# One product fewer in the last down-projection chunk, and 71 instead of 72 expert tiles, in a mixture-of-experts kernel

**Profiler page.** The page is one execution under the profiler, slowest core; times in us unless marked ns, Lnnn a source line. Parts: engine busy times, 40 slices in busy tenths (PEclk is TensorE's granted clock), DMA queues, the critical chain, the costliest instruction groups (busy, mean ns, idle before and its releaser), DMA issues.

```text
span 1380.5 us, 39775 instructions
## 1 busy us (share of the span) xinstructions
PE 1219.3 (88%) x14648; PEld 1125.7 (82%) x14649; DVE 821.9 (60%) x2217; ACT 440.9 (32%) x805; POOL 586.8 (43%) x694
## 2 busy tenths in 40 slices
PE   5989989999999999999985449999999999999930
PEld 3878978888889888897874449999999999999920
DVE  5676877977879687787775533333333333333337
ACT  2443434434344343344432112222222222222200
POOL 3444446355653566544633140142250441507645
PEclk9999989999999999999986569999999999999965
DMA  4410030030030300402004221312122121214338
GB/s 161 137 52 2 3 100 33 2 104 28 31 103 2 101 32 2 131 2 86 32 3 143 92 71 36 102 38 101 38 101 101 35 100 40 95 38 131 97 100 268
DMA packets 70208, 99.14 MB, mean 72 GB/s; under 512 B 6544, under 2 KB 62496, under 8 KB 68816
## 3 DMA queue, kind: packets, MB, share of 16 engines
q1 hardware_dynamic: 51472, 58.25, 13.2%
q0 software_dynamic: 8256, 29.76, 6.4%
q10 hardware_dynamic: 10368, 9.44, 2.0%
HBM read 60.55 MB, written 36.88 MB: 71 GB/s over the span
## 4 chain that ended last, share of the span: by engine, by line
PE 74%; DVE 11%; POOL 6%; issue 4%; DMA 2%; ACT 1%; SPq 1%; DVEq 0%; POOLq 0%; ACTq 0%
PE pM L1227 11%; PE pA L938 11%; PE pA L1214 10%; PE pS L1214 10%; PE pA L955 9%; PE pY L1028 5%; PE pM L1069 5%; PE pS L960 3%; PE pY L1238 3%; DVE AT L1343 2%; POOL h L556 2%; PE pM L1059 1%; PE pM L1194 1%; PE pM L1088 1%; DVE x_sb L1289 1%
## 5 line engine op out<-in xcount | busy, mean ns | idle before, releaser
L674 ACT ACTIVATE work<-pA 128x512 f32<-128x512 f32 x224 | 132.0, 596 | 237.5 <-PE pA L938 123.2
L1715 DVE TENSOR_TENSOR YT<-pS,YT 128x704 f32<-128x704 f32 x72 | 64.2, 892 | 199.9 <-ACT YT L880 199.9
L938 PE MATMUL pA<-hT_h,big 128*128 128x512 f32 x512 | 171.4, 401 | 2.5 <-ACT work L674 1.1
L1227 PE MATMUL pM<-big,hT_h 128*128 x864 | 160.9, 286 | 6.4 <-issue 4.4
L1214 PE MATMUL pA<-big,hC_h 128*128 x576 | 147.4, 338 | 1.1 <-DVE hC_l L1702 1.1
L1227 PEld LDWEIGHTS pM<-big,hT_h 128*128 128x128 f32 x864 | 135.2, 189 | 12.5 <-issue 10.3
L1214 PE MATMUL pS<-big,hC_h 128*128 x576 | 138.9, 323 | 0.0
L1343 DVE STREAM_TRANSPOSE AT<-sm 32x256 f32<-32x256 f32 x256 | 111.1, 434 | 46.5 <-PE pY L1028 40.5
L880 ACT ACTIVATE YT<-pA 128x704 f32<-128x704 f32 x72 | 54.7, 760 | 210.1 <-PE pS L1214 210.1
L1227 PE MATMUL pM<-big,hT_l 128*128 x432 | 121.7, 282 | 0.0
L938 PEld LDWEIGHTS pA<-hT_h,big 128*128 128x128 f32 x512 | 96.8, 189 | 28.9 <-issue 3.1
(11 more groups left out here) (221 smaller groups left out, 2973.0 us busy)
## 6 DMA issues: line engine op xcount, KB each, us to landing
expert_rows<-zrow SPq DMA_DIRECT2D x8, 1152.0 KB, 6.8
YT<-dispatched_rows SPq DMA_DIRECT2D x72, 128.0 KB, 2.1
expert_rows<-YT ACTq DMA_DIRECT2D x72, 128.0 KB, 1.7
work<-w POOLq DMA_DIRECT2D x6, 1408.0 KB, 7.2
x_sb<-x SPq DMA_DIRECT2D x8, 512.0 KB, 7.5
xr<-x SPq DMA_DIRECT2D x8, 512.0 KB, 8.1
rows<-mod_rows SPq DMA_DIRECT2D x8, 512.0 KB, 8.7
x_after_attention<-x SPq DMA_DIRECT2D x8, 512.0 KB, 3.1
```

The lines of the kernel that those rows point to most:

```text
L674: nc.scalar.activation(dst, src, ACT.Copy).then_inc(s_pe, 1)
L938: last = mm(pA[:, (KD + 7 * g + i) % 2, :], still, moving, start=(k == 0 and m == 0), stop=(k == KD - 1 and m == 2))
L1227: last = mm(pXY[:, 1, 0:D], still, moving, start=(c == 0 and m == 0), stop=(c == FC - 1 and m == 2))
L1715: v.tensor_tensor(hh[:, :, :], p13[1][:, :, 0:FF // 2], gg[:, :, :], ALU.mult).then_inc(s_mu, 1)
```

**Old kernel.**

| what | value |
|---|---|
| median of 3 runs | 1383.28 us (1381.05 to 1384.68) |
| profiled execution, its time and span | 1382.14 us, 1380.5 us |
| TensorE busy in the span | 1219.3 us (88%) |
| TensorE, VectorE busy in 1100 to 1200 us | 99.23 us, 37.80 us |
| granted clock of TensorE, 900 to 1300 us | 1.00 |
| waits put down to "issue" before weight loads of L1227, 850 to 1322 us | 9.8 us in 13 |
| hand-over from ScalarE to VectorE in one tile | 0.04 us (L880 ends at 1016.08, L1715 starts at 1016.12) |
| last store of expert rows has landed | 1326.24 us |

**Computes.**

```python
# xt: 4096 x 256, E = 8 experts, F = 704, D = 256, TOP_K = 2
scores = jax.nn.softmax(xt @ router_w, axis=-1)
expert_weights, expert_idx = jax.lax.top_k(scores, TOP_K)
h = jax.nn.gelu(jnp.einsum('td,edf->tef', xt, w1), approximate=False) * jnp.einsum('td,edf->tef', xt, v1)
y = jnp.einsum('tef,efd->ted', h, w2)
yk = jnp.take_along_axis(y, expert_idx[:, :, None], axis=1)
out = jnp.sum(expert_weights[:, :, None] * yk, axis=1) + bias
```

**Change tried.** The hidden rows' columns 704 to 767, zeros before, now hold a copy of columns 640 to 703, written by a small VectorE instruction ahead of the big multiply of each tile. So the last chunk has its 64 hidden units twice. The high weights of that chunk hold the high part in partitions 0 to 63 and the low part in partitions 64 to 127. One product of the high rows with them gives high by high and high by low together; a second, of 64 rows, gives low by high. That is 17 products instead of 18. For it the last 64 weight rows are loaded twice, and GpSimd (VectorE for expert 0) subtracts their second copy in place; the low part is then made for five chunks instead of six. Separately, every engine's tile loop runs over 71 tiles (`RUN`) instead of 72, and the counts of stores are adapted.

```diff
+RUN = 71
 ...
     def load_weights(eng, e, arrived):
 ...
-            eng.dma_start(w2_raw[0:FTAIL, 5 * D:6 * D], src[5 * P:FF, :]).then_inc(arrived, 16)
+            for half in range(2):
+                eng.dma_start(w2_raw[half * FTAIL:(half + 1) * FTAIL, 5 * D:6 * D],
+                              src[5 * P:FF, :]).then_inc(arrived, 16)
 ...
     # GpSimd, low_weights (experts 1 to 7)
                 low(w13_l, w13_raw, w13_h, s_wl)
-                low(w2_l, w2_raw, w2_h, s_wl)
+                pool.wait_ge(s_disp, 16 * BATCH * TOPK * TT)
+                pool.wait_ge(s_wl, 2 * e + 1)
+                nc.gpsimd.tensor_tensor(w2_h[FTAIL:P, 5 * D:6 * D], w2_raw[FTAIL:P, 5 * D:6 * D],
+                                        f32(w2_h)[FTAIL:P, 5 * D:6 * D], ALU.subtract).then_inc(s_wt, 1)
+                pool.wait_ge(s_wt, e)
+                low(w2_l[:, 0:5 * D], w2_raw[:, 0:5 * D], w2_h[:, 0:5 * D], s_wl)
 ...
     # VectorE, first_expert_low (expert 0)
-                v.tensor_tensor(w2_l, w2_raw, f32(w2_h), ALU.subtract).then_inc(s_wl, 1)
+                v.tensor_tensor(w2_h[FTAIL:P, 5 * D:6 * D], w2_raw[FTAIL:P, 5 * D:6 * D],
+                                f32(w2_h)[FTAIL:P, 5 * D:6 * D], ALU.subtract)
+                v.tensor_tensor(w2_l[:, 0:5 * D], w2_raw[:, 0:5 * D], f32(w2_h)[:, 0:5 * D],
+                                ALU.subtract).then_inc(s_wl, 1)
 ...
     # TensorE, down
-                    for m, (still, moving) in enumerate(parts(rows_c, w)):
+                    pairs = parts(rows_c, w)
+                    if c == FC - 1:
+                        pairs = ((rows_c[0], w[0]), (rows_c[1][0:FTAIL, :], w[0][0:FTAIL, :]))
+                    for m, (still, moving) in enumerate(pairs):
                         last = mm(pXY[:, 1, 0:D], still, moving,
-                                  start=(c == 0 and m == 0), stop=(c == FC - 1 and m == 2))
+                                  start=(c == 0 and m == 0), stop=(c == FC - 1 and m == 1))
 ...
     # TensorE, end of the tile loop (the loop itself covers tiles 4 to 69, as before)
-            tile(TILES - 2, 0, TILES // 2 - 1)
-            tile(TILES - 1, 1, TILES // 2 - 1, more=False)
-            down(TILES - 2)
-            hidden_transposed(TILES - 1)
-            down(TILES - 1)
+            tile(RUN - 1, 0, RUN // 2, more=False)
+            down(RUN - 2)
+            hidden_transposed(RUN - 1)
+            down(RUN - 1)
 ...
     # VectorE, gated
                 dve.wait_ge(s_gl, j + 1)
                 dve.wait_ge(s_m1, j + 1)
                 if some(j):
                     dve.wait_ge(s_th, j)
+                v.tensor_tensor(hh_flat[:, FF:FC * P], p13[1][:, 1, FF // 2 - FTAIL:FF // 2],
+                                gg[:, 1, FF // 2 - FTAIL:FF // 2], ALU.mult)
                 v.tensor_tensor(hh[:, :, :], p13[1][:, :, 0:FF // 2], gg[:, :, :], ALU.mult).then_inc(s_mu, 1)
```

More of the change, by code:

```diff
@@ L295, in build @@
         s_win, s_win2 = sem("s_win"), sem("s_win2")
+        s_wt = sem("s_wt")
         s_xh, s_hdh = sem("s_xh"), sem("s_hdh")
@@ L447, in _ @@
             load_rows(1, 1)
-            with sp.Fori(0, TILES // 2 - 1) as pair:
+            with sp.Fori(0, RUN // 2 - 1) as pair:
                 for n in range(2):
@@ L451, in _ @@
                     load_rows(pair * 2 + (n + 2), n)
+            sp.wait_ge(s_tx, RUN - 2)
+            load_rows(RUN - 1, 0)
             sp.wait_ge(s_plan, 1)
@@ L627, in weights @@
                 load_weights(pool, e, s_win2)
-                pool.wait_ge(s_win2, 48 * e - 48)
+                pool.wait_ge(s_win2, 64 * e - 64)
                 high(w13_h, w13_raw, s_wh)
@@ L639, in _ @@
             pool.wait_ge(s_wl, 2 * EXPERTS)
-            stores = pool.value_load(stores_i[0:1, 1:2], min_val=16, max_val=8 * TILES)
+            stores = [pool.value_load(stores_i[0:1, n:n + 1], min_val=16, max_val=8 * (RUN + 1 - 2 * n)) for n in range(2)]
             pool.wait_ge(s_yst[0], 16)
             for n in range(2):
-                pool.wait_ge(s_yst[n], stores)
+                pool.wait_ge(s_yst[n], stores[n])
+            pool.wait_ge(s_yst[0], 16)
             def gather(dst, which, b, arrived):
@@ L659, in _ @@
             for n in range(2):
-                pool.wait_ge(s_yst[n], 8 * TILES)
+                pool.wait_ge(s_yst[n], 8 * (RUN + 1 - 2 * n))
             for b in range(BATCH):
@@ L823, in group2 @@
                 if tail(b) and not head(b):
-                    act.wait_ge(s_win, 48)
+                    act.wait_ge(s_win, 64)
                     high_weights(0)
@@ L860, in _ @@
             over_batches(act, body)
-            act.wait_ge(s_win, 96)
+            act.wait_ge(s_win, 128)
             high_weights(1)
@@ L890, in _ @@
             tile(1, 1, True)
-            with act.Fori(1, TILES // 2 - 1) as pair:
+            with act.Fori(1, RUN // 2) as pair:
                 tile(pair * 2, 0, True)
                 tile(pair * 2 + 1, 1, True)
-            tile(TILES - 2, 0, True)
-            tile(TILES - 1, 1, False)
-            store_rows(TILES - 1, 1)
+            tile(RUN - 1, 0, False)
+            store_rows(RUN - 1, 0)
         @block.tensor
@@ L1693, in result_rows @@
                 did(v.tensor_scalar(stores_i[:, 0:1], cumf[:, EXPERTS - 2:EXPERTS - 1], 1.5, 0.5, ALU.add, ALU.mult))
-                v.tensor_scalar(stores_i[:, 1:2], stores_i[:, 0:1], 16.0, None, ALU.mult).then_inc(s_plan, 1)
+                did(v.tensor_scalar(stores_i[:, 1:2], stores_i[:, 0:1], float(RUN // 2), 16.0, ALU.min, ALU.mult))
+                v.tensor_scalar(stores_i[:, 0:1], stores_i[:, 0:1], 16.0, None, ALU.mult).then_inc(s_plan, 1)
             def take_rows(j, n):
@@ L1738, in _ @@
             tiles(0)
-            with dve.Fori(1, TILES // 2 - 1) as pair:
+            with dve.Fori(1, RUN // 2 - 1) as pair:
                 tiles(pair)
[L1741 to L1744, removed]
+            take_rows(RUN - 1, 0)
+            gated(RUN - 2)
+            result(RUN - 3, 0, RUN // 2 - 1)
+            hidden_low(RUN - 2)
+            gated(RUN - 1)
+            result(RUN - 2, 1, RUN // 2 - 1)
+            hidden_low(RUN - 1)
+            result(RUN - 1, 0, RUN // 2)
             def finish(b, n):
```

**After the run.** The edit cost 0.53% of the run time.

The changed kernel takes 1389.41 us (median of 15 runs, 1384.62 to 1396.86), the kernel before 1382.99 us on the same chip (1376.86 to 1386.03). The ratio is 1.0053, with a 95% interval of 1.0039 to 1.0068: it became slower by about 0.5%, although it does one tile fewer (71 instead of 72) and one product fewer in each tile that is left (17 instead of 18).

The account below looks back on a forecast made before the run. The prediction took the expert stage as bound by TensorE, but only just. Its terms, -6.9 + 2.9 - 1.3 - 0.3 (first tiles at a lower clock) = -5.6 us, gave 1377.7 us, between 1374.0 and 1381.5.

Parts of the forecast that it names:

- the step that failed: Down projection on TensorE: the removed product was worth 2.13/18 = 0.12 us, shortening the work that hides the VectorE chain.
- The tile that goes: Expert stage's tile loop: the 72nd tile goes, wholly on the path, 6.9 us less.
- The small multiply: VectorE, ahead of the big multiply: adds about 0.15 us; transposes load 0.05 us later, costing 2.9 us over some 58 tiles.
- 0.12 us gained in one tile of six: One tile per loop turn, where TensorE waits 0.68 us for issue: chain has room, 0.12 us gained, 1.3 us in all.
- The way in which it could end slower: Tile loop: small multiply costs full 0.23 us, stopped TensorE 0.12 us to restart; +0.25 us per tile, about 1389 us; slower 0.07.
- The weights' extra work: Preparation of the expert weights: the extra work is hidden behind a whole expert.

**Why the prediction was wrong.**

I had forecast 1377.7 us, faster; it is 1389.4 us, slower by 0.5%. Point by point:

- **Main cause, and the step that failed: the change of shape in TensorE, which the sum put at nothing.** The forecast took the down projection of 17 products as 0.12 us shorter than that of 18, as if all were equal. But the 17th product takes 64 rows where the one ahead of it and the transposes behind it take 128. In the changed kernel the weight load of that product starts 0.32 us after the one ahead of it, and the next one again 0.32 us later, where full products follow at 0.12 us: about 0.20 us at each change, 0.40 us per tile. With that product alone made full, the kernel took 1376.3 us instead of 1389.4 us, and six tiles 42.18 us instead of 43.16 us. In the kernel before, with nothing changed but its 18th product cut to 64 rows, the time rose by 1.2% (1.0066 to 1.0173 as a ratio), and the tile of 6.87 us grew to 7.21 us. Three such products in a row cost what one costs (ratio 1.0128 against 1.0119), with full pitch between them. Of the 0.40 us a part falls into waits that were there already, and the removed product gives 0.12 us back, so the mean tile grows by 0.185 us, 13.1 us in 71 tiles, against one tile of 7.0 us saved. The Trainium skill, page TensorEngine Tiling (Array Packing), section Key Properties, says that "Changing tiling mode (not just tile) drains the TensorE"; if the 64*128 in the trace's rows is such a mode beside 128*128, these traces agree, with 0.20 us for each change; the drain itself is in no row, only the late weight loads. The Trainium skill, page TensorE: Matmul & The Clock Gate, section Why this matters for your kernels, says for K = 32, a product over 32 rows: "K=32 single mm = same time as K=128". No run here has 32 rows; with 64 the traces show the same time only between products of one shape (0.12 us a step), and not across the borders (0.32 us).
- **The tile that goes: right.** It was put at 6.9 us. With 71 tiles alone the kernel took 1376.2 us, 7.0 us below the kernel before beside it, and its tiles stayed as they were.
- **The small multiply: right in mechanism for every second tile only, nearly right in size, and not the cause.** I had said that it adds 0.15 us to a chain (gelu, multiply, transposes) with 0.10 us of slack, 0.05 us a tile in 58 tiles. That was read from one tile. In the kernel before, the tiles alternate: in every second one the down projection waits about 0.12 us for issue, and the transposes load 0.22 to 0.27 us after the multiply's end instead of 0.14 us. Put alone into the kernel before, the small multiply starts the big one 0.14 us later and lengthens the tiles where the chain is tight by 0.04 us; the others grow by 0.08 us, because the wait for issue ahead of their down projection grows. The time rose by 0.3% (1.0008 to 1.0056). In the changed kernel it does not hold the transposes: they load 0.28 us after the multiply's end, since the stop in TensorE lasts longer. No run takes it out of the changed kernel alone, so a small share through the wait for issue in the turn's last tile is not excluded.
- **0.12 us gained in one tile of six, where TensorE waits for issue: wrong, though small (1.3 us of the sum).** With 17 full products that tile stayed at 7.53 us and the wait for issue ahead of its down projection grew from 0.68 to 0.83 us. It is not that fewer products make a longer wait: with all 18 and the small multiply added it grew to 0.82 us too. It grew wherever the transposes of the tile ahead loaded right behind the multiply (0.05 us after its end instead of 0.14 us), and it shrank to 0.34 us where they loaded 0.53 us behind it; why is open. The trace also has ten such tiles, where the forecast counted 11.
- **What the forecast is worth without the stops.** Its terms make 0.13 us more for six tiles (five times 0.05 us less 0.12 us), and with 17 full products the six did take 0.13 us more (42.18 against 42.05 us), in 1376.3 us, within the range. That is partly luck: three tiles grew by 0.05 us, the others hardly changed.
- **The way in which it could end slower** was named as a dearer multiply and a costly restart of a stopped TensorE, 1389 us. The time fits by coincidence, the mechanism does not: the stop is in TensorE and comes from a shape, and TensorE restarts behind a late multiply with no such cost (transposes load 0.05 us after the multiply's end).
- **The weights' extra work is hidden: right as far as the runs show.** No wait of TensorE in the loop is put down to the weights, and the kernel with 17 full products has all of that work and took 1376.3 us, where 71 tiles alone, without it, took 1376.2 us.

What the doubled rows could have brought: with full products and without the small multiply 0.06 us per tile (42.05 to 41.72 us for six), and the small multiply takes all of that back and a little more (42.18 us). So even without the stops, 17 products and the small multiply bring nothing that was measured: 1376.3 us with them, 1376.2 us with 18 products and without it, both with 71 tiles. The down projection hides the chain on ScalarE and VectorE, and in every second tile that chain sets the time as soon as the down projection is 0.09 us shorter; in the other tiles the wait for issue grew in place of the product.

**What to carry to other kernels.**

Before a product with a part of the rows is put between full ones, look whether the shape in the trace's rows (64*128 beside 128*128) changes: here each change cost 0.20 us, more than the whole product of 0.12 us. Filling up with rows of zeros, or with rows whose extra term does no harm, keeps the shape; such a full product took its ordinary 0.12 us here. Where a product is taken out of a stretch that hides another engine's chain, its worth is at most the slack of that chain, and whatever is added to the chain is taken off it. The reading of one tile does not stand for all: look at several in a row. And the busy share of PE does not show such stops, while the pitch of the weight loads does.

**What the runs showed of the hardware.**

- A change of a matmul's rows from 128 to 64, or back, delays the next weight load by 0.20 us at a granted clock of 1.00 (pitch 0.32 instead of 0.12 us), the same in the changed kernel and in the kernel before with one or three such products. Within the three the pitch was 0.12 us.
- A matmul of 64 rows that follows such a change is shown with 0.39 us instead of 0.28 us: its load and its start stand at the same time (1008.05), where the matmul of a full product starts 0.11 to 0.12 us behind its load (1007.62, 1007.73). So part of the stop seems to be in its record.
- On VectorE two independent multiplies back to back start 0.14 us apart when the first has 64 columns and lasts 0.22 us by its record.
- TensorE's wait for issue ahead of a turn's last down projection was about 0.8 us where the transposes ahead loaded 0.05 to 0.06 us after the multiply that releases them, 0.68 us at 0.14 us, 0.59 us at 0.28 us and 0.34 us at 0.53 us, with 17 products or 18.
